# Layer-normalisation rows on ScalarE instead of VectorE, from the second chunk's first one on

### What is the reference?

```python
def _layernorm(x, axis=-1, eps=1e-5):
    m = jnp.mean(x, axis=axis, keepdims=True)
    v = jnp.var(x, axis=axis, keepdims=True)
    return (x - m) / jnp.sqrt(v + eps)

# x: (8, 4096, 1024) float32
def attn(x, Wq, bq, Wk, bk, Wv, bv, decay, Wo, bo):
    q = x @ Wq.T + bq; k = x @ Wk.T + bk; v = x @ Wv.T + bv      # 64 wide
    # over t:  S = sigmoid(decay)[:, None] * S + outer(v_t, k_t);  o_t = S @ q_t
    return x + o @ Wo.T + bo

def ffn(x, w_gate, w_up, w_down):                                # hidden 3072
    return (silu(x @ (w_gate / 127).T) * (x @ (w_up / 127).T)) @ (w_down / 127).T

x = _layernorm(x + attn(x, ...))
x = _layernorm(x + ffn(x, ...))
```

### What does the change do?

ln1 (from chunk 1 on) and ln2 (all chunks but the last) leave VectorE. VectorE makes one small instruction for each four rows, -mean * rstd (128x4), after slot 22 of phase 1 and slot 13 of phase 0. ScalarE applies rstd * x + shift to a whole row of 128x1024 in place, ahead of its own work of slots 23, 24, 27, 28 (ln1) and 14, 15, 19, 20 (ln2); on VectorE the rows came after the work of slots 22, 23, 26, 27 and 14, 15, 19, 20. The waits for finished rows move to ScalarE's semaphores.

```diff
--- before.py
+++ after.py
@@ -144,6 +144,8 @@
         sd1 = sb("sd1", [128, NSUB])
         sd2 = sb("sd2", [128, NSUB])
         nb = sb("nb", [128, NSUB])
+        nb1 = sb("nb1", [128, NSUB])
+        nb2 = sb("nb2", [128, NSUB])
         epst = sb("epst", [128, 1])
         nhalf = sb("nhalf", [128, NSUB])
         PB = [es.enter_context(nc.psum_tensor("pb%d" % i, [128, 512], F32)) for i in range(8)]
@@ -171,6 +173,7 @@
 
         v_set, v_wl, v_un, v_qk, v_kT, v_at, v_st, v_ao, v_r1, v_mv1, v_ap1 = [sem("v_" + n) for n in (
             "set", "wl", "un", "qk", "kT", "at", "st", "ao", "r1", "mv1", "ap1")]
+        v_nb1, v_nb2 = sem("v_nb1"), sem("v_nb2")
         v_fill, a_i2 = sem("v_fill"), sem("a_i2")
         v_al, v_v, v_xl, v_rs2, a_sd = sem("v_al"), sem("v_v"), sem("v_xl"), sem("v_rs2"), sem("a_sd")
         v_y, v_xc, v_lo, v_c, v_h, v_s, v_dn, v_mv2, v_ap2, v_own = [sem("v_" + n) for n in (
@@ -412,7 +415,7 @@
                     else:
                         e.wait_ge(v_ap1, i - 1)
                 else:
-                    e.wait_ge(v_ap1, 2 + (n - 1) * NSUB + i + 1)
+                    e.wait_ge(a_ap1, 2 + (n - 1) * NSUB + i + 1)
                 if n > 0 and i > 0:
                     e.wait_ge(a_y, a_y0(n) + 2 * i)
                 for dc in range(ND):
@@ -635,6 +638,17 @@
                                        bias=nb[:, s:s + 1], scale=sd1[:, s:s + 1])
                 ins.then_inc(a_ap1, 1)
 
+            def ln1(n, i):
+                s = XORD(n)[i]
+                e.wait_ge(v_nb1, n)
+                e.activation(xrow(n, s), xrow(n, s), AF.Identity, bias=nb1[:, s:s + 1],
+                             scale=sd1[:, s:s + 1]).then_inc(a_ap1, 1)
+
+            def ln2(c, s):
+                e.wait_ge(v_nb2, c + 1)
+                e.activation(xrow(c, s), xrow(c, s), AF.Identity, bias=nb2[:, s:s + 1],
+                             scale=sd2[:, s:s + 1]).then_inc(a_ap2, 1)
+
             def x1_hi0(hf, p):
                 if p in (1, 2, 3):
 
@@ -792,7 +806,11 @@
                     bs = blocks(c, ph)
                     for b, J, u, j in bs:
                         for k in range(14):
-                            g0 = g_slots(c, j, k)[0]
+                            g0, g = g_slots(c, j, k)
+                            if c > 0 and ph == 0 and g in (14, 15, 19, 20):
+                                ln2(c - 1, {14: 0, 15: 1, 19: 2, 20: 3}[g])
+                            if n < NCH and ph == 1 and g in (23, 24, 27, 28):
+                                ln1(n, {23: 0, 24: 1, 27: 2, 28: 3}[g])
                             if n < NCH and ph == 0 and g0 is not None:
                                 if g0 % 4 == 1 and g0 < 4 * ND:
                                     x_hi(n, g0 // 4)
@@ -949,23 +967,17 @@
                                           sd1[:, s:s + 1], ALU.subtract, ALU.mult)
                 ins.then_inc(v_ap1, 1)
 
-            def ln1(n, i):
-                s = XORD(n)[i]
-                e.wait_ge(g_rs1, NSUB + n)
-                e.tensor_scalar(xrow(n, s), xrow(n, s), mv1[:, 2 * s:2 * s + 1], sd1[:, s:s + 1],
-                                ALU.subtract, ALU.mult).then_inc(v_ap1, 1)
+            def shift(o, mv, sd, done, at, out_count):
+
+                e.wait_ge(done, at)
+                e.scalar_tensor_tensor(o[:, :], mv.ap().rearrange("p (s t) -> p s t", t=2)[:, :, 0], -1.0,
+                                       sd[:, :], ALU.mult, ALU.mult).then_inc(out_count, 1)
 
             def stat2(c, s):
                 for hh in range(2):
                     step(e.bn_stats(st6[:, s * 12 + hh * 6:s * 12 + hh * 6 + 6], xhalf(c, s, hh)))
                 settle()
                 e.bn_aggr(mv2[:, 2 * s:2 * s + 2], st6[:, s * 12:s * 12 + 12]).then_inc(v_mv2, 1)
-
-            def ln2(c, s):
-                if s == 0:
-                    e.wait_ge(g_rs2, c + 1)
-                e.tensor_scalar(xrow(c, s), xrow(c, s), mv2[:, 2 * s:2 * s + 1], sd2[:, s:s + 1],
-                                ALU.subtract, ALU.mult).then_inc(v_ap2, 1)
 
             def x1_sum(n, hf, j):
 
@@ -1092,7 +1104,8 @@
 
                     if c == 0:
                         e.wait_ge(a_ap1, 2)
-                    e.wait_ge(v_ap1, 2 + c * NSUB)
+                    e.wait_ge(v_ap1, 2)
+                    e.wait_ge(a_ap1, 2 + c * NSUB)
                 dst = xhalf(c, s0 + s, hh)
                 e.scalar_tensor_tensor(dst, PB[DBANK[BANK[m]][s]][:, :], float(QSC / HSC), dst,
                                        ALU.mult, ALU.add).then_inc(v_dn, 1)
@@ -1244,8 +1257,8 @@
                                     if g == 0:
                                         e.wait_ge(v_dn, dn_before(c))
                                     stat2(c - 1, {0: 0, 1: 1, 5: 2, 6: 3}[g])
-                                if g in (14, 15, 19, 20):
-                                    ln2(c - 1, {14: 0, 15: 1, 19: 2, 20: 3}[g])
+                                if g == 13:
+                                    shift(nb2, mv2, sd2, g_rs2, c, v_nb2)
                             if n < NCH and g is not None and ph == 0:
                                 if g == 35:
                                     evac(n)
@@ -1254,8 +1267,8 @@
                             if n < NCH and g is not None and ph == 1:
                                 if g in (3, 8, 13, 18):
                                     res1(n, (g - 3) // 5)
-                                if g in (22, 23, 26, 27):
-                                    ln1(n, {22: 0, 23: 1, 26: 2, 27: 3}[g])
+                                if g == 22:
+                                    shift(nb1, mv1, sd1, g_rs1, NSUB + n, v_nb1)
                     for base, kts, j in rounds(c, ph):
                         for i in range(14):
                             dn(c, ph, base, j, i)
@@ -1285,7 +1298,7 @@
                 e.dma_start(out=xrow(n, s), in_=x_h[:, n * NSUB + s, :]).then_inc(d_x[b], 16)
 
             def store(c, s, j):
-                e.wait_ge(v_ap2, c * NSUB + j + 1)
+                e.wait_ge(a_ap2, c * NSUB + j + 1)
                 e.dma_start(out=out_h[:, c * NSUB + s, :], in_=xrow(c, s)
                             ).then_inc(d_out[(c % 2) * NSUB + s], 16)
 
@@ -1536,9 +1549,9 @@
             c = NCH - 1
             for s in (2, 3, 0, 1):
                 if s != 3:
-                    e.wait_ge(a_ap2, {2: 1, 0: 2, 1: 3}[s])
+                    e.wait_ge(a_ap2, c * NSUB + {2: 1, 0: 2, 1: 3}[s])
                 if s in (3, 1):
-                    e.wait_ge(v_ap2, c * NSUB + {3: 1, 1: 2}[s])
+                    e.wait_ge(v_ap2, {3: 1, 1: 2}[s])
                 e.dma_start(out=out_h[:, c * NSUB + s, :], in_=xrow(c, s)).then_inc(d_fin[s], 16)
             for s in range(NSUB):
                 e.wait_ge(d_fin[s], 16)
```

### What does the profiler show before the change?

How to read it: one execution, slowest core, us unless ns; L and a number is a source line. 1 busy time by engine, 2 the same in 40 slices (tenths; PEclk the granted TensorE clock), 3 DMA queues, 4 the chain that set the end, 5 groups by cost and what they waited for, 6 DMA issues and landing times.

```text
span 1977.0 us, 41905 instructions; the slowest of 8 cores (1970.9 to 1977.0 us)
## 1 busy us (share of the span) xinstructions
PE 1930.4 (98%) x14923; PEld 1446.2 (73%) x14923; DVE 1065.5 (54%) x1782; ACT 634.4 (32%) x1206; POOL 707.7 (36%) x688
## 2 busy tenths in 40 slices
PE   7899899999999999999999999999999999999998
PEld 4785666958779586886859768596786958778684
DVE  6777886545454464543545445554445545455244
ACT  4441333313433133331333213332233313333132
POOL 4441344512444034440354303543134512344031
PEclk9999999999999999999999999999999999999999
DMA  8699985734448344473536635375353744547433
GB/s 201 161 234 215 212 218 184 254 134 170 135 131 276 111 171 144 147 254 109 180 113 205 213 121 173 116 233 189 113 176 124 228 167 126 167 125 218 126 126 123
DMA packets 114193, 337.36 MB, mean 171 GB/s; under 512 B 10211, under 2 KB 42468, under 8 KB 113990
## 3 DMA queue, kind: packets, MB, share of 16 engines
q1 hardware_dynamic: 92038, 269.52, 42.4%
q0 software_dynamic: 13888, 50.47, 10.8%
q10 hardware_dynamic: 8064, 14.68, 2.5%
HBM read 303.70 MB, written 49.81 MB: 179 GB/s over the span
## 4 chain that ended last, share of the span: by engine, by line
PE 90%; DVE 3%; DMA 3%; issue 2%; ACT 1%; POOL 1%; SPq 0%; DVEq 0%; ACTq 0%; POOLq 0%
PE pb L471 56%; PE pb L517 28%; PE pb L419 1%; PE pb L329 1%; PE pb L330 1%; PE pb L331 1%; DMA wreg<-wdn_s 1%; DMA wreg<-wguT 1%; DMA xt<-x 1%; PE pb L403 1%; PE pb L402 1%; DMA ws<-xT 0%; DVE xt L1097 0%; PE pb L347 0%; DVE ws L1058 0%
## 5 line engine op out<-in xcount | busy, mean ns | idle before, releaser
L471 PE MATMUL pb<-x1H,wreg 128*128 128x256 f16 x5376 | 1183.3, 273 | 17.1 <-ACT ws L707 7.9
L471 PE MATMUL pb<-x1L,wreg 128*128 128x256 bf16 x5376 | 1183.3, 273 | 0.0
L1360 POOL TENSOR_TENSOR hL<-ws,hH 128x512 bf16<-128x512 f32 (+1 forms) x375 | 423.7, 1148 | 935.5 <-ACT hH L723 935.5
L471 PEld LDWEIGHTS pb<-x1H,wreg 128*128 128x128 f16 x5376 | 526.5, 98 | 89.0 <-issue 22.8
L471 PEld LDWEIGHTS pb<-x1L,wreg 128*128 128x128 f16 x5376 | 526.5, 98 | 64.9
L517 PE MATMUL pb<-wreg,hH 128*128 128x512 f16 x1344 | 510.5, 380 | 7.2 <-DVE xt L1097 5.3
L517 PE MATMUL pb<-wreg,hL 128*128 128x512 f16 x1344 | 510.4, 380 | 0.0
L1097 DVE SCALAR_TENSOR_TENSOR xt<-pb,xt 128x512 f32<-128x512 f32 x252 | 172.5, 690 | 288.0 <-PE pb L517 287.1
L723 ACT CAST hH<-ws 128x512 f16<-128x512 f32 (+1 forms) x375 | 203.0, 575 | 269.2 <-DVE ws L1069 182.9
L517 PEld LDWEIGHTS pb<-wreg,hH 128*128 128x128 f16 x1344 | 131.6, 98 | 167.6 <-issue 17.5
L517 PEld LDWEIGHTS pb<-wreg,hL 128*128 128x128 bf16 x1344 | 131.7, 98 | 150.8 <-issue 1.1
(11 more groups left out here) (183 smaller groups left out, 1439.5 us busy)
## 6 DMA issues: line engine op xcount, KB each, us to landing
wreg<-wgu_s SPq DMA_DIRECT2D x294, 512.0 KB, 3.9
wreg<-wdn_s SPq DMA_DIRECT2D x98, 768.0 KB, 4.3
xt<-x POOLq DMA_DIRECT2D x32, 512.0 KB, 9.1
wgu_s<-wreg SPq DMA_DIRECT2D x24, 640.0 KB, 8.5
xs<-xT ACTq DMA_DIRECT2D x56, 256.0 KB, 5.2
out<-xt POOLq DMA_DIRECT2D x28, 512.0 KB, 6.6
wreg<-wguT POOLq DMA_DIRECT2D x24, 512.0 KB, 11.8
wdn_s<-wreg SPq DMA_DIRECT2D x12, 640.0 KB, 6.1
```

The costliest lines, as they stand in the source:

```text
L471: ins = e.matmul(bank[:, uu * 256:(uu + 1) * 256], wreg[:, wb[uu] + ku * 128:wb[uu] + ku * 128 + 128], xsrc[:, off:off + 256], start=(OPEN ...
L1360: e.tensor_tensor(HT(hL, p, J, u), HSRC(b, p, width(u)), HT(hH, p, J, u), ALU.subtract).then_inc(g_lo, 1)
```

### What were the times without the change?

| | |
|---|---|
| time, median of 3 (lowest) | 1977.77 us (1975.77) |
| profiled execution, its own time | 1978.57 us |
| its span, slowest of 8 cores | 1977.0 us (cores 1970.9 to 1977.0) |
| TensorE matmul busy | 1930.4 us, 98% |
| VectorE busy | 1065.5 us, 54%, 1782 instructions |
| ScalarE busy | 634.4 us, 32%, 1206 instructions |
| GpSimd busy | 707.7 us, 36% |
| granted TensorE clock, mean by core | 0.993 to 0.995 |
| chain that ended last | TensorE 90%, VectorE 3%, DMA 3%, ScalarE 1% |

### What happened to the run time?

New time over old: 1.0023, so close to no change.

The changed kernel took 1982.32 us (median of 12, 1979.39 to 1984.91) against 1978.11 us for the kernel before. The ratio is 1.0023, with a 95% interval of 1.0014 to 1.0033: slower by 2.8 to 6.5 us, a fifth of a per cent, but clear of the measurement. The profiled execution took 1982.86 us, its span was 1981.3 us, and its cores ran from 1968.6 to 1981.3 us at a granted clock of 0.993 to 0.997.

A forecast was written before the change was run, and what follows sets the result against it. TensorE, busy 98% of the span, was taken to bound the kernel; off its path the sum is zero, and 0.5 us in all was added for waits, giving 1978.3 us, range 1975 to 1982.5.

The forecast's parts named there:

- TensorE bounds the kernel and nothing can be gained: Where the change acts, TensorE is busy 98% of the span; the some 69 us taken from VectorE are off its path.
- a full row on ScalarE takes about 1.3 us: Each normalised row on ScalarE: estimated 1.3 us, 1.63 us at most; 56 of them add 73 us of ScalarE work.
- the order on ScalarE is where it can cost: Two second-normalisation rows stand ahead of the evacuation copies of the block's first two steps; 0.5 us added in all.
- the shift is there about 0.2 us after VectorE comes to it: Ahead of the second-normalisation rows: about 0.2 us for the shifts, so first row ends near 1068.7, copy near 1069.3.
- the margin: First bank copy of a block ends half a microsecond before TensorE's step reuses the bank; about 1.1 us less in last chunk.
- the last chunk alone waits, 0.6 us: In the last chunk no projection matmuls stand between the steps, so TensorE waits perhaps 0.6 us for a copy.
- it ends slower if the shift comes a microsecond late in all seven chunks, 7 us: Shifts late behind VectorE's own waits, TensorE stalling each time for a copy: about 7 us, 1985 us.
- first-normalisation rows fall into idle time of ScalarE: First-normalisation rows come while ScalarE has idle stretches.

### Why was the prediction wrong?

The main cause of the measured 4.2 us: in phase 0 of each of the seven chunks from the second on, ScalarE waited about 1.3 us for VectorE's shift (the small product -mean * rstd, four elements a partition), and 0.95 us of that came from this instruction taking 1.11 us beside a GpSimd subtraction and not 0.16 us. The normalised row it released stood ahead of a PSUM bank copy, the copy came late, and TensorE, the bound of the kernel, stood still for 0.42 us in five of the chunks and for 0.77 and 0.81 us in the others: 3.7 us on each core. With GpSimd's subtraction made to wait for the shift, and nothing else changed, the shift took 0.16 us and the seven stops were gone (TensorE's stretches of phase 0 between the down rounds summed to 572.25 us, against 575.92 with the change and 572.25 before it).

The forecast was 1978.3 us, half a microsecond above the kernel before; the measured 1982.32 us lies 4.2 us above its 1978.11. That the range of 1975 to 1982.5 still holds it is luck: the forecast had a wait in one chunk only, and the seven waits came from a term that it had too small.

- **That TensorE bounds the kernel and nothing can be gained: right.** VectorE lost 63 us of work and no stretch became shorter. With only the first normalisation's rows moved to ScalarE the phase-0 stretches summed to 572.25 us, those of phase 1 to 535.99 us, both as before.
- **That a full row on ScalarE takes about 1.3 us: right.** It took 1.24 us, and ScalarE's busy time rose by 60.2 us where the prediction had 73. The Trainium skill, "ScalarE: Activation LUTs", section "What ACT_TABLE_LOAD costs", gives 186 ns + 0.833 ns for each element + about 93 ns for each operand that is a pointer, which is an estimate of 1.225 us for 1024 elements with both scale and bias so given; the trace's 1.238 and 1.244 us agree.
- **That the order on ScalarE is where it can cost, with the row ahead of the copy of a block's first step: right.** With the rows behind the copies, the same work on the same engine lost nothing (572.25 us).
- **That the shift is there about 0.2 us after VectorE comes to it: the step that failed.** The prediction put the end of the first bank copy at 1069.3, 2.1 us after VectorE reached the point at 1067.20 and half a microsecond before TensorE's step. In the trace of after, the copy ended at 1072.50, 2.9 us after the shift's start at 1069.59. The row was in fact shorter than assumed; the shift was 0.9 us longer. So the copy came 0.8 us later than forecast, 0.3 us more than the margin, and TensorE went on only 0.15 us after its end, a hand-over that the prediction's sum left out: together the loss of 0.42 us.
- **That the last chunk alone waits, 0.6 us: its lack of projection matmuls counted, but in all seven chunks there was a wait.** It lost 0.81 us. The missing matmuls took 0.99 us of margin from it (the prediction had 1.1), and VectorE's product before the sums (L1070) took 0.69 us there and not 1.28 us, as no GpSimd split ran beside it: 0.42 + 0.99 - 0.6 = 0.81. In the chunk that lost 0.77 us the same product took 1.64 us, 0.36 more than in the others. Why its neighbour fell otherwise in that chunk, on all cores, is open; with the first normalisation's rows back on VectorE it was another chunk.
- **That it ends slower if the shift comes a microsecond late in all seven chunks, 7 us:** this is what happened, at half the size, since the margin took up part of each microsecond. The reason was another than the one named (VectorE's own waits), and the rows hinted at it: VectorE's row of the second normalisation took 0.80 us at best, and 1.65 us at just this place in all seven chunks, beside the same GpSimd subtractions. The prediction counted the 1.65 us as work that leaves with the row. About half of it, 0.85 us, was a price of the place, and both small instructions tried there paid about as much, 0.95 us.
- **That first-normalisation rows fall into idle time of ScalarE: right.** Phase 1 took 535.98 to 535.99 us in every kernel, and its shift, with no GpSimd work beside it, took 0.16 us.

### What carries over to other kernels?

A tiny instruction that hands over between two engines can be priced by what runs beside it and not by its size, as here; where the work it replaces was twice as long as its best case, look at that place first. Before work is put ahead of something that feeds the bounding engine, compute the time left there, chunk by chunk, with the slowest duration of every link: here 0.5 us of margin met 0.9 us of delay. Work taken off an engine that does not bound brought nothing here, so such a move should be placed where it cannot cost: behind the copies, or with its small operand made some slots ahead, both of which ran at the old speed.

### What did the runs show of the hardware?

Where a VectorE instruction read two SBUF tensors beside a GpSimd subtraction of two, one of them waited for a whole instruction of the other. GpSimd's two subtractions of 128x512 took 2.27 us when VectorE was done before them, and 2.68 us when the first was recorded from 1069.12, while a VectorE sum of two SBUF tensors ran until 1069.67; the shift behind that sum then ended only at 1070.70, about one subtraction (1.13 us, half of 2.27) after the sum. It took 1.11 us and not 0.16 us, and a plain product of the same size took 1.115 us there and 0.151 us three slots earlier. So a short VectorE instruction could lose six times its length, and a stream of VectorE instructions did not keep GpSimd out: GpSimd got in between two of them. The Trainium skill, "SBUF — State Buffer", section "Who interferes with whom", says that a VectorE instruction with two SBUF inputs contends with a GpSimd instruction that reads SBUF, and that the second one is blocked for the whole of the first. By that rule both forms of the shift had to be held, as they were; the trace agrees, with 1.11 us beside the subtraction and 0.16 us without it.

Not every VectorE instruction was held. From the kernel before, VectorE and GpSimd just behind the second normalisation's first two rows (start us, us, instruction):
```profile
1070.33 1.27 DVE L1025 TENSOR_TENSOR ws<-pb,ws 128x512 f32<-128x512 f32 x2
...
1066.73 5.81 POOL L1360 TENSOR_TENSOR hL<-ws,hH 128x512 bf16<-128x512 f32 x4 [2.99 <-ACT hH L723]
```
These two sums read one tensor from a PSUM bank (pb) and one from SBUF, and took 1.27 us for both with GpSimd's subtractions running beside them, 0.69 us or less each, as such sums do where no GpSimd work runs beside them. The normalised row that stood there before, with one 128x1024 tensor read and written in SBUF, was lengthened, to 1.65 us. So GpSimd's work did not slow every instruction at this place; it mattered which operands the VectorE instruction had, and the runs do not part these further.
